# A state-space layer with one input product and one output product, halves swapped by transfers, and the direct term by transposes into the output's accumulation

### What is the reference?

```python
y_mod = _ln(y) * (1 + scale_a[:, None]) + shift_a[:, None]
Lam_bar = exp(Lam * dt)                                  # complex, 64
B_bar = ((Lam_bar - 1.0) / Lam)[:, None] * (B_re + 1j * B_im)
Bu = einsum('bld,pd->blp', y_mod, B_bar)
xs[l] = Lam_bar * xs[l - 1] + Bu[l]                      # associative_scan over l
a_y = 2.0 * einsum('blp,dp->bld', xs, C_re + 1j * C_im).real + D_diag * y_mod
y = y + gate_a[:, None] * a_y
```

### What was edited?

One input product is left (BU); ScalarE copies it to SBUF, and two transfers write its two halves swapped into BU_SWAPPED. TAB_S now carries the sign of the half. The sum of the rotation moves from GpSimd to VectorE. After the scan two transfers swap the state's halves, and VectorE rotates back by two multiplies and a subtraction into one operand, so one output product is left. The direct term is folded into a second ScalarE output of the normalized input (XND), which eight transposes write into the output's banks before the product accumulates on it. The S5 normalization, its transposes and the input product each come one step earlier.

```diff
             # SyncE
+            def s5_swaps(j):
+                alone(sp, s5["bu_out"], j + 1)
+                halves_swapped(BU_SWAPPED, BU, s_bu)       # two transfers of 64 x 512
+                alone(sp, s5["scan"], j + 1)
+                halves_swapped(STATE_SWAPPED, STATE, s_state)
             # GpSimd: gated_weights
-                for i in range(2):
-                    g.tensor_tensor(WGF[:, i, :], WC[:, i, :], ...)
-                for k in range(KT):
-                    g.tensor_tensor(DGF[:, k, :], IDENT[:, :], DG[:, k, bass.ds(j, 1)].to_broadcast([P, P]), ...)
+                g.tensor_tensor(WGF, WC, ...)
             # GpSimd: end of a frame
-                    alone(pool, s5["t2"], f)
-                    g.tensor_tensor(ROT, T1, T2, ALU.add).then_inc(s5["rot"], 1)
             # ScalarE, in the steps of a frame
-                    if with_s5 and ft == 2:
+                    if with_s5 and ft == 1:
                         for k in range(KT):
                             a.activation(XNF2[:, k, :], bank[T_BANK + k], ...)
+                    if with_s5 and ft == 2:
+                        for k in range(KT):
+                            a.activation(XND[:, k, :], bank[T_BANK + k], ACT.Identity,
+                                         bias=DIRECT[:, 1, k, bass.ds(j, 1)], scale=DIRECT[:, 0, k, bass.ds(j, 1)])
                     if with_s5 and ft == 3:
-                        a.activation(WG[:, 0, :, :], WGF[:, :, :], ACT.Copy)
-                        a.activation(DGP[:, 0, :, :], DGF[:, :, :], ACT.Copy)
-                    if with_s5 and ft == 5:
-                        for m in range(2):
-                            a.activation(CYP[:, m, 0, :], CYF[:, m, :], ACT.Copy)
+                        act.wait_ge(s5["bu_full"], j + 1)
+                        a.activation(BU, bank[S5_BANK], ACT.Copy).then_inc(s5["bu_out"], 1)
+                        a.activation(WG[:, 0, :], WGF, ACT.Copy)
+                    if with_s5 and ft == 6:
+                        act.wait_ge(s5["cyx"], j + 1)
+                        a.activation(CYP[:, 0, :], CYX, ACT.Copy).then_inc(s5["cy_hi"], 1)
             # VectorE
-                if ft == 0:
-                    ln_xhat_dve(dve, norm_s5(f), j)        # after the low part of hidden tile 0; now before it
                 if ft == 4:
                     v.tensor_tensor(T1, bank[S5_BANK], TAB_C, ALU.mult)
-                    v.tensor_tensor(T2, bank[S5_BANK + 1], TAB_S, ALU.mult)
-                    lo_of(WG[:, 1, :, :], WGF[:, :, :], WG[:, 0, :, :])
-                    lo_of(DGP[:, 1, :, :], DGF[:, :, :], DGP[:, 0, :, :])
-                if ft == 5:
+                    lo_of(WG[:, 1, :], WGF, WG[:, 0, :])
+                    dve.wait_ge(s_bu, 32 * j + 32)
+                    v.tensor_tensor(T2, BU_SWAPPED, TAB_S, ALU.mult)
+                    v.tensor_tensor(ROT, T1, T2, ALU.add)
                     v.tensor_tensor_scan(STATE, mag.to_broadcast([P, S]), ROT, 0.0, ALU.mult, ALU.add)
-                    v.tensor_tensor(CYF[:, 0, :], STATE, TAB_C, ALU.mult)
-                    v.tensor_tensor(CYF[:, 1, :], STATE, TAB_S, ALU.mult)
+                if ft == 5:
+                    v.tensor_tensor(CYC, STATE, TAB_C, ALU.mult)
+                    dve.wait_ge(s_state, 32 * j + 32)
+                    v.tensor_tensor(T1, STATE_SWAPPED, TAB_S, ALU.mult)
+                    v.tensor_tensor(CYX, CYC, T1, ALU.subtract).then_inc(s5["cyx"], 1)
                 if ft == 6:
-                    for m in range(2):
-                        lo_of(CYP[:, m, 1, :], CYF[:, m, :], CYP[:, m, 0, :])
+                    lo_of(CYP[:, 1, :], CYX, CYP[:, 0, :])
             # TensorE
-                for m in range(2):
-                    parts(bank[S5_BANK + m], [... WB[:, p, 2 * m + k, :], XN2[:, k, q, :] ...])
+                parts(bank[S5_BANK], [... WB[:, p, k, :], XN2[:, k, q, :] ...])
             ...
+                for tt in range(TT):
+                    for k in range(KT):
+                        nc.tensor.matmul(into[:, c0 + k * P:c0 + (k + 1) * P], XND[:, k, at], IDENT[:, :],
+                                         start=tt % 2 == 0 and k == 0, stop=False, is_transpose=True, ...)
                 for tt in range(TT):
-                    parts(into[:, c0:c0 + D], [... CYP[:, m, p, at], WG[:, q, m, :] ... for m in range(2)], stop=False)
-                    for k in range(KT):
-                        op = parts(into[:, c0 + k * P:c0 + (k + 1) * P], [... XN2[:, k, p, at], DGP[:, q, k, :] ...], ...)
+                    op = parts(into[:, c0:c0 + D], [(lambda p: CYP[:, p, at], lambda q: WG[:, q, :])], start=False)
             ...
-                    if with_s5 and ft == 4:
+                    if with_s5 and ft == 3:
                         s5_inputs_pe(f - 1)
-                    if with_s5 and ft == 2:
+                    if with_s5 and ft == 1:
                         transpose_norm(norm_s5(f), s5["t_full"])
                     if with_next and ft == 5:
+                        pe.wait_ge(s5["xnd"], 2 * f)
                         transpose_norm(norm_next(f, with_s5), ffn["t_full"])
```

More of the change, by code:

```diff
@@ L135, in cond_seq_kernel @@
 def cond_seq_kernel(nc, x, vecs, cond, wmod, bgate, wqkv, bv, wo, bo, w1_0, w2_0, b2_0,
-                    b_st, b_sw, c_st, c_sw, w1_1, w2_1, b2_1, out):
+                    b_st, b_sw, c_st, w1_1, w2_1, b2_1, out):
     ctx = ExitStack()
@@ L149, in cond_seq_kernel @@
         XN2 = sb("XN2", [P, KT, 2, S], F32R)
-        CYP = sb("CYP", [P, 2, 2, S], F32R)
+        CYP = sb("CYP", [P, 2, S], F32R)
         WQ = sb("WQ", [P, 3072], F32R)
@@ L169, in cond_seq_kernel @@
         DG = sb("DG", [P, KT, B])
+        DIRECT = sb("DIRECT", [P, 2, KT, B])
         STAT = sb("STAT", [P, TT, 6])
@@ L202, in cond_seq_kernel @@
         HF = PT[:, 2048:3072].rearrange("p (s t) -> p s t", s=2)
-        CYF = PT[:, 3072:4096].rearrange("p (m t) -> p m t", m=2)
+        CYC, CYX = PT[:, 3072:3584], PT[:, 3584:4096]
+        BU, BU_SWAPPED, STATE_SWAPPED = STATE, T2, T1
         TMP = PT[:, 3072:4096].rearrange("p (a t n) -> p a t n", a=2, t=2)
@@ L207, in cond_seq_kernel @@
         TAB_C, TAB_S = AO[:, 0:512], AO[:, 512:1024]
-        B_ST, B_SW, C_ST, C_SW = (AO[:, 1024 + 256 * i:1280 + 256 * i] for i in range(4))
+        B_ST, B_SW, C_ST = (AO[:, 1024 + 256 * i:1280 + 256 * i] for i in range(3))
         B2_0, B2_1, GB2 = (AO[:, 2048 + 256 * i:2304 + 256 * i] for i in range(3))
[L210 to L217, removed]
+        BB, WC, WGF, BBT = (AO[:, 3072 + 256 * i:3328 + 256 * i] for i in range(4))
+        XND = AO[:, 4096:5120].rearrange("p (k t) -> p k t", k=KT)
+        WB = WQ[:, 0:512].rearrange("p (s k n) -> p s k n", s=2, k=KT)
+        WG = WQ[:, 512:1024].rearrange("p (s n) -> p s n", s=2)
         PS = [ctx.enter_context(nc.psum_tensor(f"bank{i}", [P, 512], F32)) for i in range(4, 8)]
@@ L289, in cond_seq_kernel @@
         s5 = {n: sem(f"{n}_s5") for n in
-              ("t_full", "xnf", "xn_hi", "xn_ready", "bu_full", "t1", "t2", "rot", "scan", "cyf", "cy_hi", "cy_lo",
-               "wgf", "wg_hi", "wg_lo", "out_full", "out_free", "bb_t", "bbt", "wb_hi", "wb_lo")}
+              ("t_full", "xnf", "xnd", "xn_hi", "xn_ready", "bu_full", "bu_out", "t1", "t2", "rot", "scan", "cyc", "cys",
+               "cyx", "cy_hi", "cy_lo", "wgf", "wg_hi", "wg_lo", "out_full", "out_free", "bb_t", "bbt", "wb_hi", "wb_lo")}
+        s_bu, s_state = sem("bu_swapped"), sem("state_swapped")
         MT_FIRST = 4
@@ L483, in _ @@
             sp.dma_start(B2_1, b2_1.partition_broadcast(P)).then_inc(s_s5raw, 16)
-            for dst, src in ((B_ST, b_st), (B_SW, b_sw), (C_ST, c_st), (C_SW, c_sw)):
+            for dst, src in ((B_ST, b_st), (B_SW, b_sw), (C_ST, c_st)):
                 sp.dma_start(dst, src).then_inc(s_s5raw, 16)
@@ L487, in _, with halves_swapped @@
             sp.dma_start(RAW2, w2_1).then_inc(s_raw1, 16)
+            def halves_swapped(to, of, done):
+                for h in range(2):
+                    sp.dma_start(to[NS * h:NS * (h + 1), :], of[NS * (1 - h):NS * (2 - h), :]).then_inc(done, 16)
+            def s5_swaps(j):
[3 more added lines that the diff above has]
+                halves_swapped(STATE_SWAPPED, STATE, s_state)
+            s5_swaps(0)
+            with sp.Fori(1, B) as j:
+                s5_swaps(j)
             ov = out.rearrange("b (t p) d -> p (b t) d", p=P)
@@ L661, in coefficients @@
                 tt_(ci, ci, r2, ALU.mult)
-                sgn, nci, scr, s2 = col("sgn"), col("nci"), col("scr"), col("s2")
+                sgn, nci, s2 = col("sgn"), col("nci"), col("s2")
                 link(g.memset(sgn[0:NS, :], 1.0))
@@ L698, in state_tables @@
                     n_ *= 2
-                    if n_ < S:
-                        link(op)
-                op.then_inc(s5_tables, 1)
+                    link(op)
```

(105 more changed lines are left out.)

3 lines of the change are left out of this document (removed).

### What does the profiler show before the change?

One profiled execution on the slowest core, in us unless ns is written; L12 is line 12 of the kernel. 1 busy time (PEld: TensorE's weight loads), 2 busy tenths in 40 slices (PEclk: granted clock), 3 DMA queues, 4 the chain that ended last, 5 costly groups with the idle time before them and its releaser, 6 DMA issues.

```text
span 546.3 us, 9012 instructions
## 1 busy us (share of the span) xinstructions
PE 496.1 (91%) x3004; PEld 332.2 (61%) x3004; DVE 388.5 (71%) x615; ACT 290.7 (53%) x509; POOL 168.5 (31%) x355
## 2 busy tenths in 40 slices
PE   3677899899998999989988898899999979999996
PEld 3354444334533454334333797798988968898986
DVE  3288688978789867888874639869777997637443
ACT  2312567667576755777675545235444744253452
POOL 4135476301003100757810254223051253031200
PEclk9988899899999999999999899999999999999999
DMA  8946025332133432442010600000000000101011
GB/s 294 253 109 136 20 41 143 91 64 57 41 78 77 78 78 52 91 93 41 1 58 23 212 1 1 1 2 0 0 0 1 1 1 2 40 0 38 0 40 38
DMA packets 17248, 31.38 MB, mean 57 GB/s; under 512 B 1856, under 2 KB 7744, under 8 KB 16448
## 3 DMA queue, kind: packets, MB, share of 16 engines
q1 hardware_dynamic: 17216, 30.97, 22.5%
HBM read 11.83 MB, written 2.10 MB: 25 GB/s over the span
## 4 chain that ended last, share of the span: by engine, by line
PE 70%; DVE 14%; ACT 7%; issue 4%; DMA 2%; POOL 1%; SPq 0%; DVEq 0%; ACTq 0%; POOLq 0%
PE bank L1252 49%; PE banks L1252 16%; DVE STK L1076 3%; ACT PT L885 2%; DVE MX L1069 2%; PE banks L370 2%; DVE XN L378 1%; DVE STAT L345 1%; PE bank L1325 1%; DVE XH L363 1%; DMA PT<-in_wmod 1%; ACT STK L954 1%; ACT AO L920 1%; DMA STK<-STK 1%; DVE XN L376 1%
## 5 line engine op out<-in xcount | busy, mean ns | idle before, releaser
L1252 PE MATMUL bank<-STK 128*128 128x256 f32 (+1 forms) x1024 | 203.1, 329 | 10.9 <-ACT PT L885 8.6
L1252 PEld LDWEIGHTS bank<-STK 128*128 128x128 f32 (+1 forms) x1024 | 140.5, 190 | 87.9 <-ACT PT L885 64.4
L1069 DVE TENSOR_REDUCE MX<-banks 128x2 f32<-128x1024 f32 x128 | 154.7, 1221 | 21.6 <-PE banks L1252 20.8
L885 ACT ACTIVATE PT<-bank 128x512 f32<-128x512 f32 x256 | 139.1, 597 | 55.2 <-PE bank L1252 53.5
L1076 DVE TENSOR_TENSOR STK<-PT,STK 128x512 fp32r<-128x512 f32 (+1 forms) x68 | 57.6, 851 | 63.0 <-ACT STK L954 62.8
L1252 PE MATMUL banks<-XN,STK 128*128 128x512 f32 x384 | 101.5, 403 | 0.7 <-ACT STK L954 0.4
L1252 PE MATMUL banks<-STK 64*128 64x512 f32 x256 | 96.8, 472 | 1.8 <-DMA STK<-STK 1.4
L947 ACT ACTIVATE PT<-banks,VEC_SB 128x512 f32<-128x512 f32 x64 | 44.1, 689 | 98.4 <-PE banks L1252 95.7
L1252 PEld LDWEIGHTS banks<-XN,STK 128*128 128x128 f32 x384 | 68.7, 190 | 17.1 <-ACT STK L954 3.9
L1252 PE MATMUL bank<-PT,AO 128*32 128x512 f32 x512 | 68.8, 610 | 0.0
L355 POOL TENSOR_SCALAR VE<-MV 128x4 f32<-128x4 f32 x16 | 7.5, 468 | 148.9 <-DVE MV L349 148.9
(11 more groups left out here) (123 smaller groups left out, 509.5 us busy)
## 6 DMA issues: line engine op xcount, KB each, us to landing
STK<-STK SPq DMA_DIRECT2D x64, 256.0 KB, 4.2
PT<-in_wmod SPq DMA_DIRECT2D x1, 2560.0 KB, 12.4
X<-in_x SPq DMA_DIRECT2D x4, 512.0 KB, 13.3
WRAW<-in_w SPq DMA_DIRECT2D x2, 1024.0 KB, 6.5
PT<-in_w SPq DMA_DIRECT2D x2, 1024.0 KB, 8.2
out_y<-X SPq DMA_DIRECT2D x8, 256.0 KB, 2.2
WRAW<-in_wqkv SPq DMA_DIRECT2D x1, 768.0 KB, 6.9
PT<-in_wmod SPq DMA_DIRECT2D x1, 512.0 KB, 5.7
```

The costliest lines, as they stand in the source:

```text
L885: a.activation(PTV[:, kt, j, :], bank[4 + j % 2], ACT.Exp, scale=SCALE).then_inc(exp_done, 1)
L1069: v.reduce_max(MX[:, (s // 4) % 2, :, (s // 2) % 2, 2 * (s % 2) + half], PS1[:, 2 * half:2 * half + 2, :], AX_X).then_inc(s1_free, 1)
L1252: return nc.tensor.matmul(out_, lhsT, rhs, start=start, stop=stop, skip_group_check=True)
```

### How fast was the old version?

| | |
|---|---|
| median of 3 runs | 551.82 us |
| lowest and highest | 548.3, 551.88 us |
| profiled execution, its own time | 549.06 us |
| span of the profiled execution | 546.3 us |
| granted TensorE clock, mean | 0.984 |
| busy: TensorE, VectorE, ScalarE, GpSimd | 91%, 71%, 53%, 31% |
| chain that ended last: TensorE, VectorE, ScalarE, issue | 70%, 14%, 7%, 4% |
| frame 2 (369 to 400 us): busy TensorE, VectorE, ScalarE, GpSimd | 30.84, 24.94, 14.10, 7.39 us |

### Did it help?

Change in run time: +1.5%.

The changed kernel takes 556.38 us (median of 4 runs, 554.83 to 558.87) where the kernel before took 550.06 us in the same comparison (4 runs). The ratio is 1.0147, 95% interval 1.0105 to 1.0188: slower by 1.5%. The profiled execution took 554.83 us, its span is 553.0 us.

The account below looks back on a forecast made before the run. The prediction took TensorE to bound the steady state-space frames: 4.6 us less work per frame, reduced by expected waits to some 2.5 us in three frames, 7 to 8 us in all, giving 544 us, between 535 and 553 us.

Parts of the forecast that it names:

- 4.6 us of TensorE per frame: Input and output products in the state-space frames: halving one and replacing the other removes 1.37 + 3.22 us, 18 us over four frames.
- VectorE would stand 1 to 2.5 us per frame for the transfers: State's path after the scan: transfers land in 2.2 to 4.2 us, about 1.5 us of VectorE work in their shadow.
- the prediction's sum: TensorE saving of 4.6 us per frame less expected waits, leaving some 2.5 us per frame in three frames.
- the price of "one step earlier": Input product, asked for before its split operand is sure to be there: about 1 us more per frame.
- At the change of layer: VectorE sets the pace there; 4.05 us normalization now stands ahead of the first hidden tile; no gain or loss counted.
- Less GpSimd work beside it: Normalization at the change of layer: said to help, against a later scan (1.22 us) that hurts; nothing counted.
- The strongest way to the other side: Both transfers take 4 us or more, stalling engines over 5 us per frame: about 558 us; slower by over 1%: 0.12.

### Why was the prediction wrong?

**The main cause.** The change was slower because it moved the normalization of the state-space part, its transposes and the input product one step earlier in the frame: TensorE waited 22.0 us for the normalized input where it had waited 3.4 us. With all state-space work put back by one step, and one input product, one output product and the transfers kept, the kernel took 541.57 us, 1.1% below the kernel before (ratio 0.9888, 0.9827 to 0.995). The move alone, made in the kernel before, cost 3.1% (565.35 us; 1.0232 to 1.0379). Both edits point the same way: the rest of the change, taken together, is a gain, and the slowdown came with the move. In the changed kernel the move did its harm together with a collision: with the move kept, and GpSimd's work held back until the normalization was written, the kernel took 542.72 us (ratio 0.989, 0.9847 to 0.9932). Either edit by itself undid the whole loss.

**How it works.** The normalization cannot start before the preceding frame's residual is added; then come statistics, GpSimd's inverse root and the normalizing itself. In its old place TensorE had three first products and one second product to do meanwhile; in the new place it has two first products. The removed output products (5.5 us a frame, now 2.3 us) were cover too, since they run while VectorE adds the residual and takes the statistics. TensorE's wait for the normalized input over the four frames shows both: 3.4 us in the kernel before, 7.0 us with the short products in the old place, 11.0 us with the long products in the new place, 22.0 us with the short products in the new place, as changed. (The 7.0 us leave out 4.0 us in frame 4 that TensorE stood one product earlier, for the low part of a hidden tile.) All its idle time in the stretch has the same order: 7.0, 16.6, 20.1 and 27.3 us. Two things made it dearer:

- VectorE and GpSimd got into each other's way. One of the four normalizing instructions stood through GpSimd's bias addition and took 2.49 us instead of 0.41. The addition was not new: in frame 2 of the kernel before it held the low part of a hidden tile (1.62 us instead of about 0.68), for which TensorE did not have to wait. The move put the normalization in its way. With GpSimd's work held back behind the normalization none took over 0.415 us, TensorE's wait fell to 12.0 us, and the kernel took 542.72 us. The Trainium skill, page "SBUF — State Buffer", section "Who interferes with whom", says that VectorE in a mode that uses two port pairs, which a tensor_scalar can enter, shares one pair with GpSimd, and that whichever issues first holds it for its whole instruction while the other is blocked. The trace agrees: in frame 2 the held instruction began 0.11 us after the addition of 2.39 us and ended 0.15 us after it.
- After the waits TensorE ran at the lower clock: 0.61 granted in the 5 us behind one of them, where eight transposes took 1.97 us instead of 1.09. With extra matmuls in the gap the same 5 us showed 1.00, and the kernel took 549.61 us (ratio 1.0046) though the input came no earlier. The Trainium skill, page "TensorE: Matmul & The Clock Gate", section "What's actually happening", says that idleness brings the clock to 1.2 GHz and activity to 2.4 GHz; these traces agree: 0.61, a mean over both levels, behind the idle time, and 1.00 with the gap filled.

**The account.** The kernel with the extra matmuls gives the work at full clock: they widened four runs of first products by 3 x (6.54 - 2.91) + (10.16 - 2.91) = 18.1 us, which leaves 133.2 - 18.1 = 115.1 us. So in the S5 stretch the change removed 133.7 - 115.1 = 18.6 us of TensorE work, paid 124.2 - 115.1 = 9.1 us for the lower clock and 27.3 - 7.0 = 20.3 us in idle time: +10.8 us, the measured difference of the stretch. This divides single executions. Not all of the 9.1 us comes back when the clock holds: with the extra matmuls the stretch was 7.4 us shorter (144.1 against 151.5), since 1.7 us went to more idle time, and by the ratios the kernel gained 1.0%.

**Point by point.**

- That the change takes 4.6 us of TensorE per frame away, 18 us in all, was right: 18.6 us.
- That VectorE would stand 1 to 2.5 us per frame for the transfers was right: 6.9 us over four frames, and they land in 2.3 us. Without the transfers the kernel took 551.11 us (ratio 1.0066), a little over 4 us less than the changed kernel by the ratios: about 1 us per frame, which is what the prediction's sum took off, though that is the low end of its own range for the stand.
- The step that failed is the price of "one step earlier". The prediction put it at about 1 us per frame and looked only at the input product's wait for its split operand, which was 4.4 us over four frames (1.5 us before), 1.1 us each, as predicted. It did not look at the consumer before that: the transposes, which wait for the normalized input and were moved too. In frame 2 of the kernel before there was no wait, since the work between covered the normalization; that the move took this work away could be read from the order of the instructions. In the changed kernel TensorE waited 4.0 to 5.3 us before them in frames 1 to 3 and 8.5 us in frame 4, 22.0 us in all against 3.4 us.
- At the change of layer the prediction saw the normalization's 4.05 us move ahead of the first hidden tile and counted nothing. It took 3.87 us, and the longest wait, 8.5 us, stands there. Less GpSimd work beside it, which the prediction counted on as a help, did not keep the bias addition off the normalization: in frame 2 the normalization took 3.66 us where it had taken 1.37 us.
- The clock was not in the sum at all; 9.1 us.
- The strongest way to the other side was named as the transfers. They landed in 2.3 us and not in 4, and were a minor part; the loss came by another way.
- Without the move the prediction's figure, 544 us, would have been close, 541.57 us, but in part by luck. Even then only 4.5 us of the 18.6 us come back in the stretch, because TensorE idles 16.6 us instead of 7.0 and runs at 0.96; its waits there are for the normalized input (7.0 us) and for low parts of hidden tiles (4.7 us, and the 4.0 us in frame 4), and none of any length is for the split operand, for which the prediction took off 1 us per frame.

**What stays open.** Holding GpSimd back made up for the move in the changed kernel but gained nothing in the kernel before with the move (568.1 us, lowest 567.34, against 565.35, highest 566.49: if anything slower). There the trace shows the collision on a later VectorE instruction, 1.77 us instead of about 0.68, and the wait for the split input grew from 5.5 to 10.3 us. So taking the collision away is a cure in the changed kernel, and not for an early normalization in general. In the kernel before with the move the matmuls are the same (884 against 883), so the stretch, 19.0 us longer, divides into 13.1 us more idle time and 5.9 us more busy time at a clock of 0.96 instead of 1.00; what a full clock alone would give back there was not tried.

### What carries over to other kernels?

When work is moved earlier, list every consumer that moves with it and ask what the bottleneck engine still has to do until that consumer's operand is there; removed work on that engine was also cover for another engine's chain. Price a new wait with what follows it: here 20.3 us more idle time brought 9.1 us of slower matmuls. Before a chain goes to a new place, see what GpSimd does at that moment, and when GpSimd is pushed back, see what it meets then.

### What did the runs show of the hardware?

The lower clock came after a short wait as well, but not after every one. In the kernel with the steps put back, TensorE waited 1.89 us in frame 2 and the first product behind the transposes was 2.66 us wide in the timeline, while waits of 2.78 us in frame 1 and of 1.95 us in frame 3 were followed by one of 1.64 us. And transposes follow the clock as products do: the same eight took 1.09 us and 1.97 us.
